# All output projections ahead of the feed-forward batches, and the ninth path beside the router

### Which function is being tuned?

```python
# attention's end: heads' results times W_unify
y = out @ W_unify + b_unify
x = x + _layernorm(y)
# feed-forward part, on xf = _layernorm(x)
x_mixed = mix_kernel[0] * xp[:, :-2] + mix_kernel[1] * xp[:, 1:-1] + mix_kernel[2] * xp[:, 2:]   # xp: xf padded by one token
h = jnp.einsum('bsd,pdm->bspm', x_mixed, W1) + b1
stacked_paths = jnp.einsum('bspm,pmd->bspd', h, W2) + b2
scores = jnp.tanh(x_mixed @ Wo1 + bo1) @ Wo2 + bo2
weights = jax.nn.one_hot(jnp.argmax(scores, axis=-1), P)
collapsed = jnp.einsum('bspd,bsp->bsd', stacked_paths, weights)
x = x + _layernorm(_layernorm(xf + collapsed) * gamma + beta)
```

### What was edited?

All 16 products of the output projection are issued ahead of the feed-forward batches, straight from `comb`, through eight banks first and then through banks 0 to 3, 4, 5, 2 and 3; those of the fourth batch stand behind the first transposes. Their results go to `ysb` for the first batch and for the others into the parts of `comb` that have been read. The copies `gather` and `keep` go; the features have two buffers instead of a copy into `comb`. The ninth path's 64 columns join the router's 64 in one product of 128 rows; ScalarE writes that path with its bias to `path`, and VectorE multiplies it with the mask read from its bank. Eight inner products of a batch are left of ten, and eight mask copies. All masks are products over 128 rows of `choice` where nine were before. The loops over the batches are unrolled. The diff, cut to its core:

```diff
@@ -80,15 +76,15 @@
         bd = sb("bd", [P, 3 * U, P])
-        spread = sb("spread", [NP, NP * DM + NP], BF16)
+        spread = sb("spread", [P, PP * P], BF16)
         wu = sb("wu", [P, U, E])
...
         mixk = sb("mixk", [P, 3, U])
-        w1 = sb("w1", [P, U, NP * DM + NP])
-        b1c = sb("b1c", [P, PP])
+        w1 = sb("w1", [P, U, (NP - 1) * DM])
+        b1c = sb("b1c", [P, FULL])
         w2 = sb("w2", [P, PP, E])
-        wo1 = sb("wo1", [P, U, DM])
-        bo1c = sb("bo1c", [DM, 1])
+        wo1 = sb("wo1", [P, U, P])
+        bo1c = sb("bo1c", [P, 1])
         wo2 = sb("wo2", [DM + 1, NP])
...
@@ -161,24 +157,34 @@
-        combs = part([P, U, T], start=0)
-        ysb = part([P, TILES, E])
-        xf = part([P, TILES, E])
+        ysb = part([P, TILES, E], start=0)
+        xfs = [part([P, TILES, E]) for _ in range(2)]
         xfT = part([P, U, T + 2])
...
         hid = part([P, T])
+        path = part([P, T])
         eq = part([P, TILES, NP])
...
         onehot = part([P, TILES, NP + 1], BF16)
-        choice = part([NP, T], BF16)
+        choice = part([P, T], BF16)
         maskb = part([P, 2, CHUNK], BF16)
...
+        def projected(b):
+            if b == 0:
+                return ysb
+            return comb[:, U * (b - 1):U * b, :].rearrange("p u (t e) -> p (u t) e", e=E)
...
+        Y_BANK = [k % 8 for k in range(12)] + [4, 5, 2, 3]
...
@@ -272,6 +276,11 @@
+        def hm_count(b, m):
+            batches, m = divmod(m, CHUNKS * FULL)
+            return CHUNKS * PP * (b + batches) + m // FULL * PP + m % FULL + 1
...
@@ -376,15 +385,15 @@
                     const(pool.memset(desc[:, p:p + 1], float(NP - p)))
-                const(pool.memset(w1[:, :, NP * DM:], 0.0))
-                const(pool.memset(b1c[DM:P, PP - 1:PP], 1.0))
-                inner = spread[:, 0:NP * DM]
+                const(pool.memset(w2[0:DM, PP - 1, :], 0.0))
+                inner = spread[:, 0:(NP - 1) * DM]
                 const(pool.memset(inner, 1.0))
-                select(inner, ALU.is_ge, 0.0, 0, [[1, NP * DM]], -DM)
-                select(inner, ALU.is_ge, 0.0, DM - 1, [[-1, NP * DM]], DM)
-                const(pool.memset(spread[:, NP * DM:], 0.0))
-                select(spread[:, NP * DM:], ALU.not_equal, 1.0, 0, [[-1, NP]], 1)
+                select(inner, ALU.is_ge, 0.0, 0, [[1, (NP - 1) * DM]], -DM)
+                select(inner, ALU.is_ge, 0.0, DM - 1, [[-1, (NP - 1) * DM]], DM)
+                const(pool.memset(spread[:, (NP - 1) * DM:], 0.0))
+                select(spread[:, NP * DM:], ALU.not_equal, 1.0, 1 - NP, [[0, DM]], 1)
+                select(spread[:, (NP - 1) * DM:(NP - 1) * DM + NP], ALU.not_equal, 1.0, 0, [[-1, NP]], 1)
                 assert made[0] == ALL_MADE
...
@@ -583,32 +591,15 @@
-            def gather(b, first=False):
-                act.wait_ge(comb_ready, U * (b + 1))
-                act.sem_inc(held, 1)
-                if not first:
-                    act.wait_ge(y_done, 4 * b)
-                    act.sem_inc(held, 1)
-                act.copy(combs[:, :, :], comb[:, bass.ds(U * b, U), :]).then_inc(combs_ready, 1)
-            def features(b, h, first=False):
-                if not first:
-                    act.wait_ge(xf_kept, b)
+            def features(b, h):
+                if b >= 2:
+                    act.wait_ge(ffn_read, 4 * (b - 1))
                 act.wait_ge(xf_shift, b + 1)
-                act.sem_inc(held, 1)
                 for t in range(h * HT, (h + 1) * HT):
-                    ins = act.activation(xf[:, t, :], xall[:, bass.ds(TILES * b + t, 1), :].rearrange("p n e -> p (n e)"),
+                    ins = act.activation(xfs[b % 2][:, t, :], xall[:, TILES * b + t, :],
                                          ACT.Identity, bias=shift_r[:, t:t + 1], scale=ln_r.rstd[:, t:t + 1])
...
-            def keep(b):
-                act.wait_ge(xf_ready, HALVES * (b + 1))
-                act.sem_inc(held, 1)
-                act.copy(comb[:, bass.ds(U * b, U), :].rearrange("p n t -> p (n t)"),
-                         xf.rearrange("p t e -> p (t e)")).then_inc(xf_kept, 1)
...
@@ -621,29 +612,35 @@
                 if not first:
-                    act.wait_ge(inner_done, CHUNKS * PP * b)
+                    act.wait_ge(inner_done, CHUNKS * FULL * b)
                 for u in range(U):
...
-            def hidden(b):
+            def hidden(b, first=False):
                 for c in range(CHUNKS):
                     act.wait_ge(hid_done, CHUNKS * b + c + 1)
+                    if not first and c == 0:
+                        act.wait_ge(hm_ready, CHUNKS * PP * b)
+                    act.activation(path[DM:P, c * CHUNK:(c + 1) * CHUNK], bank(6 + c)[DM:P, :], ACT.Identity,
+                                   bias=bo1c[DM:P, 0:1])
                     act.activation(hid[0:DM, c * CHUNK:(c + 1) * CHUNK], bank(6 + c)[0:DM, :], ACT.Tanh,
-                                   bias=bo1c[:, 0:1]).then_inc(hid_ready, 1)
+                                   bias=bo1c[0:DM, 0:1]).then_inc(hid_ready, 1)
...
                     act.wait_ge(choice_done, CHUNKS * b + c + 1)
-                    act.copy(choice[:, c * CHUNK:(c + 1) * CHUNK], bank(6 + c)[0:NP, :]).then_inc(choice_copied, 1)
+                    act.copy(choice[0:NP, c * CHUNK:(c + 1) * CHUNK], bank(6 + c)[0:NP, :]).then_inc(choice_copied, 1)
             def mask(b, k, first):
-                i = CHUNKS * PP * b + k
-                r = pair_rows(k % PP)
-                if k >= 2 or not first:
-                    act.wait_ge(hm_ready, i - 1)
-                act.wait_ge(mask_done, i + 1)
-                act.copy(maskb[0:r, k % 2, :], bank(2 + k % 2)[0:r, :]).then_inc(mask_copied, 1)
+                c, pp = divmod(k, PP)
+                if pp == FULL:
+                    return
+                m = FULL * c + pp
+                if m >= 2 or not first:
+                    act.wait_ge(hm_ready, hm_count(b, m - 2))
+                act.wait_ge(mask_done, CHUNKS * PP * b + k + 1)
+                act.copy(maskb[:, m % 2, :], bank(2 + k % 2)).then_inc(mask_copied, 1)
...
@@ -678,21 +671,15 @@
                 act.sem_inc(stored[h], 16)
-            gather(0, True)
-            gather(1)
             for h in range(HALVES):
-                features(0, h, True)
-            act.wait_ge(consts, ALL_MADE + 3)
+                features(0, h)
+            act.wait_ge(consts, ALL_MADE + 5)
             for u in range(U):
...
             begin_mix(0, True)
-            keep(0)
-            hidden(0)
-            sequence(0, True, False, True)
-            with act.Fori(1, B - 2) as b:
-                sequence(b, False, False, True)
-            sequence(B - 2, False, False, False)
-            sequence(B - 1, False, True, False)
+            hidden(0, True)
+            for b in range(B):
+                sequence(b, b == 0, b == B - 1, b < B - 2)
             last_norm(B - 1, 1)
...
@@ -906,17 +893,16 @@
-            def attended(b, k, first):
-                if not first and k == 0:
-                    dve.wait_ge(xf_shift, b)
+            def attended(b, k):
                 dve.wait_ge(y_done, 4 * b + k + 1)
-                dve.tensor_tensor(ysb[:, 2 * k:2 * k + 2, :], bank(6 + k % 2).rearrange("p (t e) -> p t e", e=E),
+                dve.tensor_tensor(projected(b)[:, 2 * k:2 * k + 2, :],
+                                  bank(Y_BANK[4 * b + k]).rearrange("p (t e) -> p t e", e=E),
                                   bu[:, :, :].broadcast_to([P, 2, E]), ALU.add).then_inc(y_read, 1)
...
                 dve.wait_ge(y_read, 4 * b + 4)
-                statistics(ln_y, b, every, lambda t: ysb[:, t, :])
+                statistics(ln_y, b, every, lambda t: projected(b)[:, t, :])
...
@@ -970,13 +956,19 @@
-                i = CHUNKS * PP * b + k
                 c, pp = divmod(k, PP)
-                r = pair_rows(pp)
+                if pp == FULL:
+                    dve.wait_ge(hid_ready, CHUNKS * b + c + 1)
+                    dve.wait_ge(mask_done, CHUNKS * PP * b + k + 1)
+                    dve.tensor_tensor(hm[:, pp, c * CHUNK:(c + 1) * CHUNK], path[:, c * CHUNK:(c + 1) * CHUNK],
+                                      bank(2 + k % 2), ALU.mult).then_inc(hm_ready, 1)
+                    return
+                m = FULL * c + pp
+                i = CHUNKS * FULL * b + m
                 dve.wait_ge(inner_done, i + 1)
                 dve.wait_ge(mask_copied, i + 1)
-                dve.scalar_tensor_tensor(hm[0:r, pp, c * CHUNK:(c + 1) * CHUNK], bank(k % 2)[0:r, :],
-                                         b1c[0:r, pp:pp + 1], maskb[0:r, k % 2, :], ALU.add,
+                dve.scalar_tensor_tensor(hm[:, pp, c * CHUNK:(c + 1) * CHUNK], bank(m % 2),
+                                         b1c[:, pp:pp + 1], maskb[:, m % 2, :], ALU.add,
                                          ALU.mult).then_inc(hm_ready, 1)
...
@@ -984,12 +976,10 @@
```

(136 more changed lines are left out.)

### What did one profiled run look like?

The page is one execution under the profiler, slowest core; times in us unless marked ns, Lnnn a source line. Parts: engine busy times, 40 slices in busy tenths (PEclk is TensorE's granted clock), DMA queues, the critical chain, the costliest instruction groups (busy, mean ns, idle before and its releaser), DMA issues.

```text
span 894.3 us, 18854 instructions
## 1 busy us (share of the span) xinstructions
PE 785.8 (88%) x7326; PEld 347.7 (39%) x7326; DVE 339.4 (38%) x829; ACT 614.2 (69%) x751; POOL 101.1 (11%) x120
## 2 busy tenths in 40 slices
PE   4956979999999999999999999997399999999880
PEld 2533533333333333333333333335245755546260
DVE  7955960110111011100110111005654879784944
ACT  2433449998999999999999999993435154261211
POOL 5412220000000000000000000001100013121212
PEclk9979889999999999999999999999779999999995
DMA  5599340551554245424552454000000001000011
GB/s 155 171 184 214 122 151 19 74 68 23 57 71 58 29 56 71 58 35 50 71 62 31 50 71 64 7 0 1 0 1 0 1 1 47 1 25 23 7 41 47
DMA packets 43901, 49.62 MB, mean 55 GB/s; under 512 B 9317, under 2 KB 31278, under 8 KB 43862
## 3 DMA queue, kind: packets, MB, share of 16 engines
q1 hardware_dynamic: 37218, 46.89, 30.5%
q10 hardware_dynamic: 6644, 2.23, 1.4%
HBM read 31.93 MB, written 17.17 MB: 55 GB/s over the span
## 4 chain that ended last, share of the span: by engine, by line
PE 65%; DVE 13%; ACT 8%; issue 7%; SPq 2%; DMA 2%; POOL 2%; POOLq 0%; DVEq 0%; ACTq 0%
PE psum L1207 24%; PE psum L1223 22%; ACT region L576 6%; PE psum L1333 5%; PE psum L1308 4%; PE psum L1261 2%; DMA qk_parts<-comb 2%; PE psum L1282 2%; DVE region L949 2%; PE psum L1132 1%; SPq L301 1%; PE psum L1144 1%; POOL ln_v_rstd L394 1%; DVE region L1009 1%; PE psum L1289 1%
## 5 line engine op out<-in xcount | busy, mean ns | idle before, releaser
L576 ACT ACTIVATE region<-psum 128x1024 f32<-128x1024 f32 x512 | 471.5, 1215 | 11.7 <-PE psum L1207 11.7
L1207 PE MATMUL psum<-region 99*32 99x512 bf16 x4096 | 291.7, 383 | 13.3 <-ACT region L576 7.6
L1223 PE MATMUL psum<-region 128*32 128x512 f32 x2048 | 266.5, 593 | 2.2 <-issue 1.9
L1207 PEld LDWEIGHTS psum<-region 99*32 99x32 bf16 x4096 | 98.0, 95 | 264.6 <-issue 119.6
L863 DVE STREAM_TRANSPOSE region<-psum 128x512 f32<-128x512 f32 x32 | 22.9, 717 | 430.9 <-PE psum L1223 430.8
L1308 PE MATMUL psum<-region,w 128*128 128x512 f32 (+1 forms) x160 | 81.6, 634 | 8.3 <-DVE vall L978 8.3
L1223 PEld LDWEIGHTS psum<-region 128*32 128x32 f32 x2048 | 62.4, 110 | 57.9 <-issue 6.5
L1333 PE MATMUL psum<-w,vall 128*128 128x256 f32 (+1 forms) x320 | 71.8, 382 | 0.0
L1333 PEld LDWEIGHTS psum<-w,vall 128*128 128x128 f32 (+1 forms) x320 | 59.9, 190 | 11.3 <-issue 3.3
L646 ACT CAST region<-psum 128x512 bf16<-128x512 f32 (+1 forms) x40 | 22.9, 584 | 59.6 <-PE psum L1321 58.4
L437 POOL COPY region<-vall 128x512 f32 (+1 forms) x16 | 9.8, 614 | 416.9 <-PE psum L1223 416.9
(11 more groups left out here) (128 smaller groups left out, 606.6 us busy)
## 6 DMA issues: line engine op xcount, KB each, us to landing
region<-qk_parts SPq DMA_DIRECT2D x192, 128.0 KB
qk_parts<-comb SPq DMA_DIRECT2D x48, 256.0 KB, 3.2
xall<-in_L_attn_x SPq DMA_DIRECT2D x8, 512.0 KB, 3.5
out<-region SPq DMA_DIRECT2D x8, 512.0 KB, 2.9
w<-in_L_ffn_W ACTq DMA_DIRECT2D x2, 288.0 KB
w<-in_L_ffn_W ACTq DMA_DIRECT2D x1, 512.0 KB
shift_parts<-zeros SPq DMA_DIRECT2D x1, 384.0 KB, 2.3
region<-shift_parts SPq DMA_DIRECT2D x14, 24.0 KB
```

The source lines that it names most:

```text
L576: act.activation(probs[:, s % PROBS, :], bank(2 * SLOT[s], 2), ACT.Exp, scale=SCALE).then_inc(exp_done, 1)
L1207: ins = pe.matmul(bank(2 * SLOT[s] + c)[strip:strip + 32, :], krows[g][0:ROWS, j, kt * P + strip:kt * P + strip + 32], qrows[g][0:ROWS, j, ...
L1223: ins = pe.matmul(bank(6 + c)[j * 32:(j + 1) * 32, :], vst[g][:, kt, j, :], probs[:, (m * JH + j) % PROBS, c * CHUNK:(c + 1) * CHUNK], sta ...
```

### How long did it take before?

| | us |
|---|---|
| median of 3 runs (894.29 to 896.12) | 895.23 |
| profiled execution | 895.98 |
| its span | 894.3 |
| TensorE busy | 785.8 |
| VectorE busy | 339.4 |
| ScalarE busy | 614.2 |
| GpSimd busy | 101.1 |
| mean granted clock of TensorE, share of full | 0.957 |

### Faster or slower?

The edit saved 2.3% of the run time.

The changed kernel took 873.85 us, the median of 4 runs (871.59 to 877.11), where the kernel before took 894.99 us on the same chip (4 runs, 894.29 to 896.12). The ratio is 0.977, interval 0.9748 to 0.9792. The profiled execution is the fastest of the four, 871.59 us, with a span of 869.9 us; the profiled execution before (895.98 us) is near the slowest of its kernel, so the two spans differ by 24.4 us, 3 us more than the medians.

The account below looks back on a forecast made before the run. TensorE bounds the first batch, VectorE the second, their handovers the third and fourth. Losses of 11, 4.5 and twice 3.5 make 22.5 us; less 1.5 for the head, 21 off 895.2: 874 us, range 865 to 884.

Parts of the forecast that it names:

- The first batch: First feed-forward batch, TensorE busy for all 55.8 us: loses nearly all 11.5 us of removed and moved products, taken as 11.
- The second: Second feed-forward batch: hits VectorE, busy for 47.9 of 55.6 us, whose normalization steps stay, and loses 4.5 us.
- The third and fourth: Third and fourth batches: fall towards VectorE's busy time plus handovers, about 25.5 us for the first half; lose 3.5 each.
- Masks over 128 rows: Mask products in the batches: move as many columns as before, so priced at nothing.
- The head: Between attention and the first batch: eight added projections, partly filling TensorE's idle waits, charged at 1.5 us.
- the fear that they would run at half the clock and push the product back: Head: the last four projections, just before the router's product, may run at half clock; within the 1.5 us charge.
- The wait for a bank: Head: TensorE's 8.4 us idle until VectorE reads a bank is removed by the new memory and banks.
- the eight projections: Head: projections added there, about 14 us of TensorE at full clock.
- The way to a slower time: Inner stretches and head: half clock costs about 8 and 10 us, first two batches' gain eaten; slower 0.03.
- The 900 us: Whole kernel: the end time named if the clock is half through most inner stretches and the head.

Follow-up runs that it names:

- a second profile: The changed kernel run once more, nothing altered, beside the kernel before on another chip: 875.77 us (874.26 to 877.21), ratio 0.9772.

### Why was the prediction right?

The main cause, shown by undoing each part alone: TensorE had been the busy engine in the feed-forward batches, and it lost work there. With the projections of the last two batches put back between the inner products the kernel took 882.6 us, 13.1 under the kernel before, where the whole change gives 20.4 to 21.1, so moving them to the head is worth 7 to 8 us; with the ninth path put back as its own inner product it took 882.95 us, so the merge with the router's product is worth about 8. Unrolling the loops alone left 895.5 us, the time of before. With the masks over nine rows again the kernel lay 18.8 us under the kernel before, so the fuller masks may be worth another 1.6 to 2.4 us. These parts add up to 17 to 19 us. Each difference is known to 2 to 3.5 us either way, so the 2 to 4 us that are left are not clear of noise. No run shows them alone; the copies that ScalarE no longer makes were not put back in any.

Step by step:

- The first batch was to lose 11 us of the 11.5 that left TensorE, since TensorE was busy in all of it. It lost 10.9 (11.4, and 11.2 in a second profile, if the profiles are cut at the router's choice and not at the first inner product). About 1.2 of these are the fuller masks', which the prediction had priced at nothing, so the work that left gave about 10.
- The second was to hit VectorE and lose 4.5. The mechanism was right and the size was too large: it lost 3.0 in one profile of the changed kernel and nothing in the other. In the first TensorE lost 10.2 busy us there and its waits for VectorE grew from 1.3 to 8.4 us. 3.3 of these are one wait that the prediction did not have: TensorE ran ahead through the outer products and then stood before the router's product, whose input VectorE mixes only behind its statistics. In the other profile that wait was 4.5 us and the product behind it ran at half the clock, 6.7 us instead of 3.7.
- The third and fourth were to lose 3.5 us each, for 3.8 us of products less. They lost 3.3 to 3.6 in one profile and 2.4 and 3.4 in the other. With VectorE's scale and shift left out, 3.3 us of its work a batch, they got 3.1 to 4.1 us shorter again, so VectorE's steps are what they now wait for.
- Masks over 128 rows were priced at nothing, because they move as many columns. This step was mis-sized: with nine rows the first batch took 13.3 instead of 12.1 us in a stretch that ran at full clock in both kernels. Over the whole kernel the nine-row masks came out 1.6 to 2.4 us slower, with overlapping ranges, so a total is not shown.
- The head was to cost 1.5 us for eight projections more. It came out 1.0 us shorter. The projections filled the wait for the router's input, and the fear that they would run at half the clock and push the product back was wrong the other way: the last four took 7.1 us of the gap at a granted clock of 0.99, and the product behind them took 3.7 us where it had taken 6.1 after idling. With the projections of two batches put back between the inner products the head was 2.2 us longer. The wait for a bank went as forecast, but TensorE waited 7.4 us for the features in its place. (The prediction counts the eight projections as 14 us; by its own 1.9 us each they are 15.4, and four in a row measured 7.1.)
- The way to a slower time was a clock at half through the inner stretches. Such stretches came, but short ones, and the kernel before had them too: the mean granted clock of a batch was 0.93 to 1.00 in both kernels. The dearest cost 3.0 us, in one of the two profiles of the changed kernel. The 900 us that the prediction named for this case is not the sum of its terms: 8 and 10 us on 874 make 892, and with the 15.5 us of the first two batches 907.5.

That the forecast of 21 us less met 21.1 so closely is luck: the terms' errors cancelled, as the second batch gave 1.5 to 4.5 us less and the head 2.5 us more than forecast, and the two profiles of the changed kernel have 22.7 and 18.3 us from attention's end on, with 1.7 and 1.4 us more in attention, where the change touches nothing but constants and the weights' loads.

### What carries over to other kernels?

An engine's removed work shortens a stage down to the next engine's own work and its handovers, so read each stage's second busiest engine first: 11.5 us less on TensorE gave 10.9 where VectorE was busy for 32 of 56 us and at most 3 where it was busy for 48. Work moved into a wait can be better than free, if it ends just before a product that would otherwise start behind an idle stretch. And an idle stretch that a change opens may be paid twice, as the wait and as the clock after it: here 3.0 us behind a wait of 4.5.

### What did the runs show of the hardware?

- A weight load of nine rows (0.09 to 0.11 us) and one of 128 rows (0.10 us) last the same, but the one over 128 rows started 0.43 us ahead of its product, while the product before still ran, and the one over nine rows started with its product: a pair of an inner product and masks took 2.44 us with nine rows and 2.15 with 128. The Trainium skill, page "TensorE: Matmul & The Clock Gate", section "LDWEIGHTS (loading the stationary operand)", says that a load's time goes by its columns and not by the contraction rows; the durations here agree. Its section "Step-by-step: what each phase is for" says that TensorE takes weight loads ahead of products in flight when their row groups do not conflict or when they go to the background buffer; the loads of 128 rows, started while a product was in flight, agree. Those of nine rows were not taken ahead at the same place, and no run here shows why.
- The granted clock after a wait differed between executions of one program: after 3.3 us the router's product ran in 3.70 us (2.4 GHz), after 4.5 us in 6.72 (granted clock 0.53, so 1.2 GHz for nearly all of it). In the kernels with one part changed the same product took 3.70 us after 2.6 us, 6.62 after 3.9, 5.40 after 4.4, and in the head 6.76 after 6.9. A long wait is not the only thing before a lower clock: an inner product took 3.46 us instead of 1.98 at a granted clock of 0.50, behind several waits of 0.2 to 1.4 us. The same page, section "HAM oscillation — how this bites in real kernels", describes TensorE falling back to the lower clock behind waits; the rows with the longer waits agree.
